# Sixteen units of half 1's self-attention moved into the stage before the first pass, with a second set of maxima in exchange

## What was changed

- The first stage has 78 steps instead of 73 and takes three sets of maxima instead of four. The fourth set (half 1) joins the two that are taken in the first pass; their 99 events stand every 11/6 units instead of every 8/3 (67 events).
- Sixteen units of half 1 (set 2, eight groups) leave the long loop and are put at steps 60 to 75, among half 0's projection, norm and query. They use the pairs of banks 0-1 and 2-3 in turn, so that one unit's scores can be made while the unit before is read; half 0's units keep the one pair 3-4. Their sums are copied out of bank 7 behind the stage, and the loop's later part of the same heads is added to them.
- Half 0's steps from norm_t on stand 2 or 3 numbers later; all of them but the first use bank 4.
- The four matmul groups that spread the cross queries (and their four ScalarE copies), before behind the last step, stand two by two at steps 73 and 75, in banks 5 and 6.
- The DMA queue's program loads the shift rows of set 2 before the first three tiles of context keys instead of behind them and the cross queries.

```diff
-PRE, PRE_UNITS = 4, 32
-SLOTS, HALF_GAP = 73, 4
+PRE, PRE_UNITS, HALF_0_UNITS, SECOND_AT = 3, 48, 32, 60
+SLOTS, HALF_GAP = 78, 4
-HALF_STEPS = dict(back0=56, back1=57, attn_t=59, project=61, norm_t=64, query=66, norms=69, flag=71)
+HALF_STEPS = dict(back0=56, back1=57, attn_t=59, project=61, norm_t=67, query=69, norms=71, flag=73)
+SPREADS_AT = (73, 75)
-SELF_FIRST, SELF_GROUPS = 2 * KT, 32
+SELF_FIRST, SELF_GROUPS = 2 * KT, 24

+        def unit_banks(u):
+            return 3 if u < HALF_0_UNITS else 2 * (u % 2)

-        LATER_AT = [3 + 8 * m // 3 for m in range(len(LATER))]
+        LATER_AT = [3 + 11 * m // 6 for m in range(len(LATER))]

-            return 4 if name in ("back1", "project", "query", "flag") else 3
+            return 3 if name == "back0" else 4

 # DMA queue
+            shift_rows(2)
             for j in range(3):
                 load_keys(j, kx_loaded[j])
             cross_queries(0)
-            shift_rows(2)

 # ScalarE, in the stage's loop
+                if d in SPREADS_AT:
+                    for p in range(2):
+                        queries_spread(2 * SPREADS_AT.index(d) + p)
+                if unit_behind(d) is not None:
                     self_unit(unit_behind(d))
-            for p in range(SPREAD_PAIRS):
-                act.wait_ge(s["spread_queries"], SPREAD_PAIRS + p + 1)
-                act.activation(QQ[:, 0, p, :], ps[:, 5 + p % 3, :], ACT.Copy).then_inc(s["queries_copied"], 1)

 # VectorE
-            set_reduced(PRE - 1)
+            set_out(2)
...
-                if a in (1, 2):
-                    dve.tensor_copy(OT[:, a - 1, halves[1]], ps[:, 6 + a % 2, :]).then_inc(s["self_out"], 1)
+                if a == 1:
+                    dve.tensor_tensor(OT[:, 0, halves[1]], OT[:, 0, halves[1]], ps[:, 7, :], ALU.add).then_inc(s["self_out"], 1)

 # TensorE
-                if u:
+                if u > HALF_0_UNITS:
+                    pe.wait_ge(s["self_exp"], u - 1)
+                elif u:
                     pe.wait_ge(s["self_exp"], u)
-                unit_scores(u // 2, u, 3).then_inc(s["self_ready"], 1)
+                if u == HALF_0_UNITS:
+                    pe.wait_ge(s["m_reduced"], len(EARLY))
+                unit_scores(u // 2, u, unit_banks(u)).then_inc(s["self_ready"], 1)
...
+                if d in SPREADS_AT:
+                    for p in range(2):
+                        spread_cross(2 * SPREADS_AT.index(d) + p)
+                if unit_behind(d) is not None:
+                    self_scores(unit_behind(d))
+                if products_before(d) is not None:
+                    self_products(products_before(d))
...
             pe.wait_ge(s["m_reduced"], len(EARLY))
+            pe.wait_ge(s["self_exp"], PRE_UNITS)
```

More of the change, by code:

```diff
@@ L272, in accumulator @@
             if is_self(g):
-                return 1 + 2 * (g - SELF_FIRST) // SELF_GROUPS
+                return 1 if g - SELF_FIRST < PER_SET // 2 else 2
             n = cross_index(g) // (2 * KT)
@@ L342, in unit_behind, with products_before @@
         def unit_behind(d):
-            return d - LEAD
+            if 0 <= d - LEAD < HALF_0_UNITS:
+                return d - LEAD
+            second = HALF_0_UNITS + d - SECOND_AT
+            return second if HALF_0_UNITS <= second < PRE_UNITS else None
+        def products_before(d):
+            u = d - LEAD if d - LEAD < HALF_0_UNITS + 2 else HALF_0_UNITS + d - SECOND_AT
+            first, last = (1, HALF_0_UNITS // 2) if d - LEAD < HALF_0_UNITS + 2 else (HALF_0_UNITS // 2 + 1, PRE_UNITS // 2)
+            return u // 2 - 1 if u % 2 and first <= u // 2 <= last else None
+        def unit_banks(u):
+            return 3 if u < HALF_0_UNITS else 2 * (u % 2)
         def chunk_steps():
@@ L392, in pass_events @@
         def pass_events():
-            events = [("neg", PRE - 1)]
+            events = []
             for x_ in range(PRE, SETS):
@@ L590, in _ @@
                 load_keys(j, kx_loaded[j % 3])
-                if j == 4:
+                if j == 9:
                     shift_rows(3)
-                if j == 12:
+                if j == 14:
                     shift_rows(4)
@@ L811, in key_part, with queries_spread @@
                 act.activation(kpart[:, 1, halves[h]], krem[h], ACT.Copy).then_inc(s["key_mid"], 1)
+            def queries_spread(p):
+                act.wait_ge(s["spread_queries"], SPREAD_PAIRS + p + 1)
+                act.activation(QQ[:, 0, p, :], ps[:, 5 + p % 2, :], ACT.Copy).then_inc(s["queries_copied"], 1)
             def self_unit(u):
@@ L819, in self_unit @@
                     act.wait_ge(s["self_pv"], u // 2 - 3)
-                act.activation(PR[:, u % 8, :, lo:HALF], ps[:, 3:5, lo:HALF], ACT.Exp).then_inc(s["self_exp"], 1)
+                act.activation(PR[:, u % 8, :, lo:HALF], ps[:, unit_banks(u):unit_banks(u) + 2, lo:HALF], ACT.Exp).then_inc(s["self_exp"], 1)
             chunk_turned(0)
@@ L844, in _ @@
                     query_hi(0)
-                if d == HALF_STEPS["query"] + 2:
+                if d == HALF_STEPS["query"] + 1:
                     query_mid(0)
-                if 0 <= unit_behind(d) < PRE_UNITS:
+                if d in SPREADS_AT:
+                    for p in range(2):
+                        queries_spread(2 * SPREADS_AT.index(d) + p)
+                if unit_behind(d) is not None:
                     self_unit(unit_behind(d))
-            for p in range(SPREAD_PAIRS):
-                act.wait_ge(s["spread_queries"], SPREAD_PAIRS + p + 1)
-                act.activation(QQ[:, 0, p, :], ps[:, 5 + p % 3, :], ACT.Copy).then_inc(s["queries_copied"], 1)
             for n, (g, k) in enumerate(XU):
@@ L1090, in set_out @@
                 dve.wait_ge(s["self_pv"], 8 * n + 8)
-                dve.tensor_copy(OT[:, n, halves[0]], ps[:, 7, :]).then_inc(s["self_out"], 1)
+                dve.tensor_copy(OT[:, n % 2, halves[n // 2]], ps[:, 7, :]).then_inc(s["self_out"], 1)
             def maximum(d, slot):
@@ L1182, in pass_out @@
                 dve.wait_ge(s["x_closed"], a + 1)
-                if a in (1, 2):
-                    dve.tensor_copy(OT[:, a - 1, halves[1]], ps[:, 6 + a % 2, :]).then_inc(s["self_out"], 1)
+                if a == 1:
+                    dve.tensor_tensor(OT[:, 0, halves[1]], OT[:, 0, halves[1]], ps[:, 7, :], ALU.add).then_inc(s["self_out"], 1)
+                elif a == 2:
+                    dve.tensor_copy(OT[:, 1, halves[1]], ps[:, 6, :]).then_inc(s["self_out"], 1)
                 else:
@@ L1190, in _ @@
             check_bound(0)
-            set_reduced(PRE - 1)
+            set_out(2)
             for event in LATER:
                 if event[0] == "neg":
-                    if event[1] >= PRE:
-                        set_reduced(event[1])
+                    set_reduced(event[1])
                     neg_rows(event[1])
@@ L1435, in ring @@
                     pe.wait_ge(s["m_reduced"], at)
+                if at == len(EARLY):
+                    pe.wait_ge(s["self_out"], 3)
                 return ring_bank(*event)
@@ L1577, in self_scores, with four_heads @@
                     pe.wait_ge(s["neg_rows"], 16 * 2 * SPARTS * (u // PER_SET + 1))
-                if u:
+                if u > HALF_0_UNITS:
+                    pe.wait_ge(s["self_exp"], u - 1)
+                elif u:
                     pe.wait_ge(s["self_exp"], u)
-                unit_scores(u // 2, u, 3).then_inc(s["self_ready"], 1)
-            def four_heads(v, half, e, rows, lo, bank, start=False, stop=False):
+                if u == HALF_0_UNITS:
+                    pe.wait_ge(s["m_reduced"], len(EARLY))
+                unit_scores(u // 2, u, unit_banks(u)).then_inc(s["self_ready"], 1)
+            def four_heads(v, half, e, rows, lo, bank, start=False, stop=False, last_e=1):
                 for c in range(4):
@@ L1587, in four_heads @@
                     last = mm(ps[32 * c:32 * c + 18, bank, lo:HALF], window, rows[c // 2][:, c % 2, lo:HALF],
-                              start=start and e == 0, stop=bool(stop and e == 1))
+                              start=start and e == 0, stop=bool(stop and e == last_e))
                 return last
@@ L1593, in self_products @@
                 x_, qb, kt, p = self_group(g)
-                if g == 8:
-                    pe.wait_ge(s["self_out"], 1)
+                if g in (8, 16):
+                    pe.wait_ge(s["self_out"], g // 8)
                 if g == 0:
@@ L1600, in self_products @@
                 four_heads(VS[:, kt], p // 4, p // 2 % 2, (PR[:, at], PR[:, at + 1]), first_query(qb, kt), 7,
-                           kt == 0, kt == 4 * qb + 3).then_inc(s["self_pv"], 1)
+                           kt == 0, kt == 4 * qb + 3, 1 - qb).then_inc(s["self_pv"], 1)
             def back(k, h, a):
@@ L1606, in back @@
                     pe.wait_ge(s["self_out"], 2)
-                    pe.wait_ge(s["self_exp"], PRE_UNITS)
+                    pe.wait_ge(s["self_exp"], HALF_0_UNITS)
```

(14 more changed lines are left out.)

## The computation

```python
# self-attention (x normalised)
Q = ((x @ W_dq) @ W_uq); K = ((x @ W_dkv) @ W_uk); V = ((x @ W_dkv) @ W_uv)
scores = where(causal, einsum('bqhd,bkhd->bhqk', Q, K) / sqrt(8), -inf)
x = x + (softmax(scores) @ V) @ W_o
# cross-attention, 6404 keys
q = LN(x) Wq * 8 ** -0.5; k = ctx Wk; v = ctx Wv
x = x + (softmax(q k^T) v) Wo
# feed-forward
x = x + qdq(qdq(gate * sigmoid(gate)) * up) @ lpbq(w_down).T
```

## Where the time went without the edit

| what | value |
|---|---|
| time, median of 3 runs (lowest to highest) | 969.46 us (968.21 to 977.59) |
| profiled execution: its own time, its span | 978.38 us, 976.6 us |
| granted TensorE clock, mean | 0.956 |
| TensorE matmul busy | 902.3 us (92%) |
| ScalarE busy | 846.5 us (87%) |
| VectorE busy | 597.7 us (61%) |
| exponentials of the cross units (L864) | x760, 698.9 us busy |
| exponentials of half 1's self units (L862) | x64, 49.9 us busy |

### One profiled run, no edit

How to read it: one execution, slowest core, us unless ns; L and a number is a source line. 1 busy time by engine, 2 the same in 40 slices (tenths; PEclk the granted TensorE clock), 3 DMA queues, 4 the chain that set the end, 5 groups by cost and what they waited for, 6 DMA issues and landing times. The chain is left out here.

```text
span 976.6 us, 16230 instructions
## 1 busy us (share of the span) xinstructions
PE 902.3 (92%) x6297; PEld 230.5 (24%) x6308; DVE 597.7 (61%) x1033; ACT 846.5 (87%) x985; POOL 82.3 (8%) x100
## 2 busy tenths in 40 slices
PE   6988977999999999999999999999999999999754
PEld 3443431111111222221212112112111112212223
DVE  6565682222222300026999972799995599999775
ACT  4545636999999999999999999999999999999551
POOL 4553541000000000010000000000000000000000
PEclk9769986999999999999999999999999999999976
DMA  4462311100110000012110110101101011110000
GB/s 109 143 153 56 111 37 50 31 25 26 28 35 21 26 13 1 14 41 45 38 37 26 33 39 13 37 25 38 32 14 44 19 38 31 31 38 9 1 1 21
DMA packets 53787, 37.39 MB, mean 38 GB/s; under 512 B 10428, under 2 KB 52480, under 8 KB 53696
## 3 DMA queue, kind: packets, MB, share of 16 engines
q1 hardware_dynamic: 51000, 31.21, 12.3%
q0 software_dynamic: 1632, 4.92, 1.9%
q10 hardware_dynamic: 1072, 0.15, 0.1%
HBM read 28.31 MB, written 7.87 MB: 37 GB/s over the span
## 5 line engine op out<-in xcount | busy, mean ns | idle before, releaser
L864 ACT ACTIVATE PR<-ps 128x1024 f32<-128x1024 f32 x760 | 698.9, 1250 | 4.3 <-PE ps L1800 4.0
L1587 PE MATMUL ps<-PR,VC 128*18 128x512 f32 x3040 | 402.0, 601 | 0.9 <-ACT PR L864 0.8
L1800 PE MATMUL ps<-QQ,KX 50*128 50x512 bf16 x1520 | 276.5, 385 | 16.8 <-ACT PR L864 4.4
L1800 PEld LDWEIGHTS ps<-QQ,KX 50*128 50x128 bf16 x1520 | 69.4, 93 | 396.7 <-ACT PR L864 369.3
L1100 DVE CUSTOM_DVE_ANT_0 ps<-ps,cmask 128x512 f32<-128x512 f32 (+3 forms) x128 | 60.9, 513 | 80.4 <-PE ps L1544 80.3
L1102 DVE TENSOR_REDUCE mx<-ps 128x1 f32<-128x512 f32 x64 | 42.7, 687 | 75.4 <-PE ps L1544 75.3
L1587 PEld LDWEIGHTS ps<-PR,VC 128*18 128x18 f32 x3040 | 51.0, 96 | 116.0 <-issue 98.4
L1218 DVE TENSOR_SCALAR KS<-ps 128x512 int32<-128x512 f32 x56 | 38.6, 689 | 35.4 <-PE ps L1817 35.4
L1544 PE MATMUL ps<-KS,QQ 48*128 48x512 bf16 (+1 forms) x192 | 50.7, 361 | 6.4 <-DVE mx L1100 2.2
L862 ACT ACTIVATE PR<-ps 128x1024 f32<-128x1024 f32 (+3 forms) x64 | 49.9, 974 | 4.5 <-PE ps L1567 4.5
L1218 DVE TENSOR_SCALAR C<-ps 128x512 int32<-128x512 f32 x56 | 38.6, 689 | 22.5 <-PE ps L1817 22.5
(11 more groups left out here) (201 smaller groups left out, 823.4 us busy)
## 6 DMA issues: line engine op xcount, KB each, us to landing
KX<-ctx_k_parts SPq DMA_DIRECT2D x128, 72.0 KB
KX<-ctx_k_parts SPq DMA_DIRECT2D x128, 48.0 KB
ctx_k_parts<-cpart POOLq DMA_DIRECT2D x24, 192.0 KB, 3.1
C<-in_ctx SPq DMA_DIRECT2D x12, 256.0 KB, 3.0
KX<-ctx_k_parts SPq DMA_DIRECT2D x128, 24.0 KB
q_parts<-part SPq DMA_DIRECT2D x4, 384.0 KB, 2.8
QQ<-q_parts SPq DMA_DIRECT2D x24, 64.0 KB
self_k_parts<-kpart SPq DMA_DIRECT2D x4, 192.0 KB, 3.4
```

Of the source, the lines that this page charges most:

```text
L864: act.activation(PR[:, at, :, :], ps[:, b:b + 2, :], ACT.Exp, bias=BIAS0, scale=NATURAL).then_inc(s["x_exp"], 1)
L1587: last = mm(ps[32 * c:32 * c + 18, bank, lo:HALF], window, rows[c // 2][:, c % 2, lo:HALF], start=start and e == 0, stop=bool(stop and e = ...
L1800: last = mm(ps[:, b + a, :], KX[head_rows(a), j % 3, 2 * e + k, at:at + P], QQ[head_rows(a), qb, 4 * hb + 2 * e + k, :], start=True, stop= ...
```

## On the chip

Faster: a run takes 1.4% less time than it did.

| | before | after |
|---|---|---|
| time, median of 4 runs each (lowest to highest) | 968.92 us (968.21 to 977.59) | 957.31 us (953.99 to 964.15) |
| ratio after / before, 95% interval | | 0.9863 (0.9815 to 0.991) |
| profiled execution: time, span | 978.38 us, 976.6 us | 955.95 us, 954.1 us |
| granted TensorE clock, mean | 0.956 | 0.975 |

The change makes the kernel 1.4% faster, 11.6 us between the medians. The two spans differ by 22.5 us, twice that: the profiled execution of before was a long one. So the spans are not compared as wholes but cut at five marks: the first exponential of a self unit, the first of half 0's projection chain (the transposes of the summed attention), the first cross exponential (the start of the long loop), the first self exponential inside the loop, and the last cross exponential.

What follows compares the result with a forecast made beforehand. The prediction took ScalarE to set the pace in the long loop but to have room ahead of it. Its terms summed as 969.5 - 13.6 - 4 - 1.5 + 1.5 = 952 us, range 944 to 961.

Steps and rivals of the forecast that it cites:

- The worth of sixteen units: Long loop: 16 of its 64 self units leave, at 0.85 us each, worth 13.6 us.
- The cost in the first pass: First pass: the fourth set's 32 matmuls and maxima, with short stalls from TensorE's little room and a single bank, cost 1.5 us.
- The stage ahead of the loop: Stage before the long loop: ScalarE has room for the 16 units, 21 us of work in 31; loop starts 4 us earlier.
- the first units: Start of the long loop: 1.5 us less lost, where only 7 units ran from 156.8 to 165.4 us.
- half 0's chain gain by the loss of the maxima between its steps: Stage ahead of the loop: the chain loses the maxima between its VectorE steps; no size of its own given.
- The forecast's way to the other side: Stage: units wait for shift rows and put their latency onto half 0's chain; stage grows 15 us, time 971 us.
- The sum: Whole kernel: 969.5 - 13.6 - 4 - 1.5 + 1.5 = 952 us.

## Looking back

### Why the prediction was right in its direction, and what its sum had wrong

**The main cause.** The kernel is faster because sixteen exponentials left a loop in which ScalarE never rests and went to a stage in which it did. From the first self exponential in the loop to the last cross exponential the kernel before took 567.4 and 567.5 us in two traces, the changed one 553.8: 13.6 us less. With the maxima moved alone and all units left in the loop that stretch stayed at 567.3 and 567.2 us, and the time was 969.8 us, against 968.3 us for the kernel before on the same chip. With the units moved as well it was 957.3 us. So the units bring the gain; that the maxima had to go to make room for them is how the kernel is built, and was not tried the other way.

**The worth of sixteen units: right.** The forecast took 64 units in 54.4 us, 0.85 us each, 13.6 us for sixteen. That is what the stretch lost.

**The cost in the first pass: near.** The extra 32 matmuls and maxima were to cost 1.5 us. The first pass took 190.3 us instead of 188.3 and 188.8; with the maxima moved alone 189.2 and 189.3, so 0.4 to 1.0 us is theirs.

**The stage ahead of the loop: the step that failed.** The forecast let the loop start 4 us earlier and lose 1.5 us less in its first units. From the first self exponential to the first cross exponential the changed kernel took 88.3 us against 89.8 and 89.2, a gain of 0.9 to 1.5 us, and none of it behind the start of half 0's chain (31.8 us against 31.0 and 30.4). The first seven cross units took 8.6 us, from 148.14 to 156.75, as long as before.

The term left out is TensorE's read of half 0's flag and the branch over a slow path. In the kernel before it lay largely under the twelve matmuls that spread the cross queries and were still running. From the end of the first spread copy (151.66), which releases the last three spreads, to the loop's first scores (156.34) are 4.7 us, long enough to hold the read, and leaving it out there brought the scores only 0.4 us nearer to the last copy. The change put those matmuls among the units, and left nothing for TensorE to run during the read. It stood for 4.79 us, and for 4.57 us in a variant in which the moved units had one pair of banks. The granted clock, 1.00 from 130 to 140 us, was 0.79 and 0.70 in the next two windows, so that the loop again began slowly.

With the read left out of TensorE's stream alone, that part of the stage took 26.7 us instead of 31.8 and the first pass 188.1 instead of 190.3. From the first self exponential to the first self exponential in the loop that variant took 273.0 us, 4.5 to 5.6 us less than the kernel before, where the forecast's terms for the stage, the first units and the maxima come to 4. So the rest of that step was about right. The time did not follow (958.1 us), for a reason given below.

The forecast also had half 0's chain gain by the loss of the maxima between its steps. It did: moving them alone shortened the part from the chain's start to the first cross exponential from 31.0 and 30.4 us to 27.3 and 28.0. With the units in it and the read left out it took 26.7 us, so the sixteen units themselves cost this part little. In the two traces with the maxima moved alone the read was partly bare too: the loop's first scores came 1.9 and 2.3 us behind the last spread copy, against 0.4 us with the read left out of the kernel before.

The Trainium skill, "TensorE: Matmul & The Clock Gate", The HAM clock gate (the "warmup" mystery), says that the array runs at half rate after idling and comes back once busy. By that rule the trace agrees: 0.79 and 0.70 of full clock around a hole of 4.79 us, and 1.00 from 120 to 170 us where the hole was taken away.

The Trainium skill, "Advanced Engine Details and Errata", Control Flow Timing, has a compare-and-branch at about 108 ns. The branch alone is then not the 4 to 5 us seen here. The same page, ISA Cache, says that a cache line of instructions is 16 KB, 256 instructions; the trace has 53 instruction transfers of 0.87 MB together on queue 8, 16 KB each, one of them within the hole. In the variant with one pair of banks such a transfer lies in the hole too, and with the first read left out one lies in the hole at the second read, in both kernels. That the rest of the time is the fetch of the code behind the branch fits this, and no run here shows it: the edit took out the read, the branch and the code behind it together.

**The two bank pairs.** The forecast's way to the other side was a stage 15 us longer, by a wait for the shift rows and by each unit's latency on half 0's chain. From 112 to 143 us TensorE shows no wait for a transfer, and none over 0.9 us for an exponential. With one pair for the moved units the stage grew by 6.1 us (94.4 against 88.3), and the time was 967.3 us against 969.3 us for the kernel before on the same chip, not clear of noise. So the second pair is what keeps most of the latency off the stage. With it ScalarE waited 1.7 us for units' scores in the stage, without it 6.9.

**The sum.** Over the three stretches the changed kernel's trace is 12.6 to 13.6 us shorter (832.4 us against 846.0 and 845.0), and the medians differ by 11.6. Forecast were 17.6 us and 952 us; measured were 957.3 us, inside the range of 944 to 961. Of the 17.6 us 4.0 to 5.0 are missing in the traces: 2.5 to 3.1 because the loop starts 0.9 to 1.5 us earlier and not 4, and 1.5 to 2.0 because the first pass, which was to come out even, grew. That the direction held is owed to the sixteen units; the terms for the stage and the first units brought almost nothing.

**What stays open.** Taking the read out did not make the kernel faster: 958.1 us. The stretch behind the first self exponential of the loop rose by 3.8 us, in the kernel before with the same edit by 3.9 to 4.0. In both kernels TensorE then stood still at the other half's read, for 3.19 and 3.28 us. With the first read in place the changed kernel stood there 0.34 us, and the kernel before shows no such wait. It looks as if the cost falls on whichever read comes first, so that leaving one out moves it; why that would be so was not found. Also open is why moving the maxima alone, 2.2 to 6.0 us shorter from the first self to the first cross exponential in two traces, left the timed median where it was.

### What to carry to other kernels

When one engine is never idle in a long loop, count what its instructions would cost in a stage where it has room, and give them a second buffer there: the whole change was worth 11.6 us with two pairs of banks for the moved units, and about 2 us, not clear of noise, with one. Before moving the work at the end of a stage forward, look for what runs beneath it: a register read and a branch may be hidden under queued matmuls, and come bare when those go. Leaving such a read out is worth trying only with an eye on the next one: here its cost came back there. Compare traces stretch by stretch between marks that both kernels have, and trace the unchanged kernel twice, before a difference of a few us is put down to a change.

### What the runs showed of the hardware that was not expected

- The first flag read with a branch over unused code held TensorE for 4.57 and 4.79 us with nothing queued, and cost 0.4 us with matmuls queued; beside it, VectorE's next instruction came 1.6 us after the flag in the kernel before.
- Leaving out one such read, with the code behind it, lengthened a stretch hundreds of us later by 3.8 to 4.0 us, in two kernels; in both the wait was at the other read (3.19 and 3.28 us of TensorE, against 0.34 us at most with the first read in place).
- Ahead of the first self exponential, where no instruction differs, the eight traces took 59.7 to 67.0 us. The long ones had a lower granted clock: 0.76 and 0.56 in 20 to 30 and 30 to 40 us of the first trace of the kernel before (67.0 us), 0.83 and 1.00 in those of the changed kernel (59.8 us).
